# Third x load ahead of the first stack fills, unread products in the first score slots, one tile bound per expert behind its second tile

### Which function is being tuned?

```
x = x + xattn(layernorm(x), ctx, ctx)      # 32 x 256 tokens of 256 values, 16 heads of 16
x = x + ffn(layernorm(x))                  # 8 experts, the best 2 for each token

xattn:  qp, kp, vp = q @ wq.T + bq, k @ wk.T + bk, v @ wv.T + bv
        attn = softmax(qh @ kh.T / 4);  out = (attn @ vh) @ wo.T + bo
ffn:    gates from softmax(x @ Wg.T), top 2, renormalised
        h1, h3 = x @ (W1 + A1 B1) + b1, x @ (W3 + A3 B3) + b3
        y_e = (silu(h1) * h3) @ (W2 + A2 B2) + b2;  y = sum over the 2 experts of gate * y_e
```

### What does the change do?

Three edits. First, `load_x(2)` moves from step -1 to step -2 on SP, behind the unstack of pair 0's queries and ahead of the last four fills of block 0; `load_ctx(2)` stands behind block 1's fills, where it stood before. Second, in slots 0 to 4 of step 0 PE issues one unread product each, between the transposed and the plain scores. Third, each engine keeps the end of one expert's tiles as the beginning of the next one's, so that only one bound is read per expert, and it is read behind the second tile of the expert and no longer at the expert's first tile.

```diff
-WARM = dict(begin=20, keys=28, rows=20, slot=2, tail=4)
+WARM = dict(begin=20, keys=28, rows=20, slot=2, start=1, tail=4)
+STARTING = 5
...
             for q in STEPS:
-                if q > -2 and on(q + 3):
+                if q > -1 and on(q + 3):
                     load_x(q + 3)
                     load_ctx(q + 3)
...
                 if q == -2:
-                    for side in (1, 0):
-                        unstack(0, side)
-                        restack(0, (side,))
+                    unstack(0, 1)
+                    restack(0, (1,))
+                    unstack(0, 0)
+                    load_x(2)
+                    restack(0, (0,))
                     sp.wait_ge(stacked[0], 16 * STACK_DMAS)
                     restack(1)
+                    load_ctx(2)
...
                     if 0 <= q < NB:
                         col_scores(q * SLOTS + u)
+                    if q == 0 and u < STARTING and not fill_at(q, u):
+                        keep_warm(pv_bank, WARM["start"])
...
-    def bounds(engine, e):
-
-        return [engine.value_load(at["tile_start"][0:1, e + n:e + n + 1], min_val=EARLY * n,
-                                  max_val=MAX_TILES - EARLY + EARLY * n) for n in range(2)]
+    def end_of(engine, e):
+
+        return engine.value_load(at["tile_start"][0:1, e + 1:e + 2], min_val=EARLY * (e + 1),
+                                 max_val=MAX_TILES - EARLY * (EXPERTS - 1 - e))
 
     def later_tiles(engine, early_tile, tile):
 
         engine.wait_ge(table_ready, 3)
-        for e in range(EXPERTS):
-            first, last = bounds(engine, e)
-            for n in range(EARLY if e else 0):
+        last = end_of(engine, 0)
+        early_tile(HEAD, 0, HEAD)
+        with engine.Fori(EARLY, last) as T:
+            tile(T, 0)
+        for e in range(1, EXPERTS):
+            first = last
+            for n in range(EARLY):
                 early_tile(first + n, e, n)
-            if e == 0:
-                early_tile(HEAD, 0, HEAD)
+                if n == 1:
+                    last = end_of(engine, e)
             with engine.Fori(first + EARLY, last) as T:
                 tile(T, e)
```

### What did one profiled run look like?

One profiled execution on the slowest core, in us unless ns is written; L12 is line 12 of the kernel. 1 busy time (PEld: TensorE's weight loads), 2 busy tenths in 40 slices (PEclk: granted clock), 3 DMA queues, 4 the chain that ended last, 5 costly groups with the idle time before them and its releaser, 6 DMA issues.

```text
span 1311.3 us, 34655 instructions
## 1 busy us (share of the span) xinstructions
PE 1247.3 (95%) x11734; PEld 950.9 (73%) x11734; DVE 1028.2 (78%) x3006; ACT 812.0 (62%) x1698; POOL 584.2 (45%) x742
## 2 busy tenths in 40 slices
PE   8799999999999999999998789999999999999997
PEld 6566666766667666676566568888888888888886
DVE  3779999999999999998776767767776767777664
ACT  5268777787777877778566435545555545555443
POOL 6213345554455544545316644444444443444444
PEclk9999999999999999999899889999999999999998
DMA  6678557566575664765546455555565656544444
GB/s 203 126 187 191 110 147 161 131 158 127 147 171 123 155 138 132 170 131 118 99 140 154 107 128 98 91 82 95 98 95 85 102 74 97 85 59 66 65 67 57
DMA packets 179617, 156.33 MB, mean 119 GB/s; under 512 B 105929, under 2 KB 161273, under 8 KB 175353
## 3 DMA queue, kind: packets, MB, share of 16 engines
q1 hardware_dynamic: 153586, 119.29, 41.9%
q0 software_dynamic: 25872, 35.01, 16.1%
HBM read 69.01 MB, written 66.51 MB: 103 GB/s over the span
## 4 chain that ended last, share of the span: by engine, by line
PE 84%; DMA 4%; DVE 4%; issue 4%; ACT 2%; POOL 2%; SPq 1%; POOLq 0%; ACTq 0%; DVEq 0%
PE pv_bank L836 10%; PE st_bank L820 9%; PE bank L82 8%; PE s_bank L805 8%; PE bank L83 8%; PE bank L84 8%; PE s_bank L82 4%; PE s_bank L83 4%; PE s_bank L84 4%; PE pv_bank L82 3%; PE bank L726 2%; DMA out_y<-y_out,f_token 2%; PE st_bank L83 2%; PE pv_bank L84 2%; PE st_bank L84 2%
## 5 line engine op out<-in xcount | busy, mean ns | idle before, releaser
L1060 DVE TENSOR_REDUCE maxes<-s_bank 128x2 f32<-128x512 f32 x512 | 345.8, 684 | 63.2 <-PE s_bank L805 57.2
L915 ACT ACTIVATE expo<-st_bank 128x512 f32<-128x512 f32 x512 | 300.5, 597 | 65.7 <-PE st_bank L820 63.6
L1544 POOL DMA_INDIRECT out_y<-y_out,f_token x136 | 216.4, 1591 | 25.4 <-issue 13.7
L805 PE MATMUL s_bank<-stack 65*128 65x256 bf16 x1024 | 198.6, 275 | 7.7 <-DVE maxes L1060 5.7
L820 PE MATMUL st_bank<-stack 67*128 67x256 bf16 x1024 | 198.5, 275 | 3.5 <-ACT expo L915 3.3
L1543 POOL TENSOR_TENSOR f_hold<-ones 128x1 f32<-128x1 f32 x136 | 64.3, 473 | 288.1 <-ACT y_out L1693 288.1
L1693 ACT ACTIVATE y_out<-y_sum,gate 128x256 f32<-128x256 f32 x136 | 61.7, 500 | 165.3 <-DVE y_sum L1805 149.5
L1746 DVE TENSOR_TENSOR ct_hi<-vals,ct_hi 128x256 bf16<-128x256 f32 x272 | 114.3, 421 | 43.5 <-ACT ct_hi L1664 33.9
L1664 ACT CAST ct_hi<-vals 128x256 bf16<-128x256 f32 x272 | 109.0, 401 | 62.4 <-DVE vals L1740 62.3
L1740 DVE SCALAR_TENSOR_TENSOR vals<-s_bank,b,vals 128x256 f32<-128x256 f32 x146 | 67.8, 483 | 99.3 <-ACT vals L1659 99.1
L82 PE MATMUL s_bank<-xt_hi,stack 128*128 128x256 bf16 x504 | 137.5, 273 | 7.9 <-issue 7.9
(11 more groups left out here) (236 smaller groups left out, 3073.6 us busy)
## 6 DMA issues: line engine op xcount, KB each, us to landing
stack<-qk_scratch SPq DMA_DIRECT2D x256, 128.0 KB, 4.7
qk_scratch<-qk SPq DMA_DIRECT2D x32, 512.0 KB, 3.9
x<-in_x SPq DMA_DIRECT2D x16, 512.0 KB, 7.2
ctx_in<-in_ctx SPq DMA_DIRECT2D x16, 512.0 KB, 8.0
out_y<-x SPq DMA_DIRECT2D x32, 256.0 KB, 6.5
expo<-in_w_units SPq DMA_DIRECT2D x18, 256.0 KB, 3.4
x<-in_w_units SPq DMA_DIRECT2D x18, 256.0 KB, 3.0
expert_rows<-padding SPq DMA_DIRECT2D x14, 260.0 KB, 4.5
```

The lines of the kernel that those rows point to most:

```text
L805: ins = pe.matmul(s_bank[r % 2][:, n, :], stack[k][0:ROW_K, 0, h0 + n, a * P:(a + 1) * P], stack[k][0:ROW_K, 1, h0 + n, :], start=True, st ...
L915: act.activation(expo[:, s % E_RING], st_bank[s % 2][:], ACT.Exp, scale=SCALE).then_inc(exp_done, 1)
L1060: dve.tensor_reduce(maxes[:, t, h0:h0 + 2], s_bank[r % 2][:], AX_X, ALU.max).then_inc(max_done, 1)
L1544: pool.indirect_dma_start(out=dram["y"], out_offset=bass.IndirectOffsetOnAxis(ap=token[:, a:a + 1], axis=0), in_=y_out[:, a, :], in_offset ...
```

### How long did it take before?

| | |
|---|---|
| median of 3 runs (lowest, highest) | 1315.3 us (1313.84, 1320.32) |
| the profiled execution: its own time, its span | 1313.04 us, 1311.3 us |
| PE busy | 1247.3 us, 95% of the span |
| DVE, ACT, POOL busy | 1028.2, 812.0, 584.2 us |
| mean granted PE clock | 0.984 of full speed |

### Faster or slower?

The edit saved 1.1% of the run time.

| | before | after |
|---|---|---|
| median of the runs on the same chip | 1314.57 us (4 runs) | 1299.96 us (4 runs) |
| ratio, 95% interval | | 0.9886, 0.9856 to 0.9915 |
| span of the profiled execution | 1311.3 us | 1295.9 us |

The time fell by 1.1%, which is 15 us; 1301.0 was forecast. One of the four executions of the changed kernel took 5250.5 us, which no profile of this study explains: the median of the four counts it, the ratio does not, and the other three took 1297.65, 1297.78 and 1302.14.

A forecast was written before the change was run, and what follows sets the result against it. PE, busy for 95% of the span, was taken to bound the kernel. Terms of 5.2, 4.8 and 2.9 us, 12.9 together, off 1313.0 gave 1300.1; the median was put at 1301, range 1297 to 1307.

The forecast's parts named there:

- Term 1, the bounds: At the expert boundaries, one bound load fewer shortens seven PE pauses by 0.6 us each and tile 5's by 1.0: 5.2 us.
- the lead is the same: Behind the second tile, PE's load starts as far ahead of the last product as at the boundary, 0.3 us.
- It costs nothing elsewhere: In the expert stage, fewer bound loads cost ACT, DVE and SP nothing.
- the sign forecast for this term: Seven PE "issue" pauses at second tiles' ends, 0.3 to 0.4 us idle in place of 0.93; none at the boundaries.
- The rival on leaving the loop: Expert boundaries keep 1.1 us from loop exit and code fetch, the moved load adds 0.6: 1308.5 us; chance 0.06.
- Term 2, the x load: At the front, DVE's 3.8 us wait and 1.7 from half clock go, less 0.7 for late fills: 4.8 us.
- the 0.7 us for fills that come later: Block 0's fills land 0.7 us later because the x load shares their queue; bounds nothing to 2.86 us.
- The 2.6 us that the prediction worked out by that rule: Value of the x load's move if the fills can't overtake it and none of it fits into the engines' room.
- Term 3, the products: At the start of the transposed scores, five unread products keep PE's clock at 2.4 GHz: 2.9 us.
- I take 3.9 us for it: The 6.83 us at half clock behind the first transposed scores shrink to 3.9, limited by ACT's and DVE's work.
- The slower rival: PE's clock falls more in the attention's thin end, 655.49 to 730.58; 27 us at 1.2 GHz give 1320; chance 0.03.
- The part below 1308.7: Chance 0.91: forecast (0.6), one front term missing (0.2), both (0.1), half the failing bounds (0.06); 1308.7 is 0.5% from no change.

The follow-up runs named there:

- x_ahead_of_unstack: The changed kernel with the third x load issued ahead of the first pair's query unstack instead of behind it; ratio 0.9921 to the kernel before.
- ctx_too: The changed kernel with the third context load also issued right behind the third x load, ahead of the stack's fills; ratio 0.9900 to the kernel before.
- no_products: The changed kernel without the five unread products; ratio 0.9926 to the kernel before.
- products_alone: The kernel before with only the five unread products added in slots 0 to 4 of step 0; ratio 0.9989.
- warm_head: The changed kernel with PE's bound read inside the second tile and ten unread products ahead of a wait in tiles 2 to 4; 1294.63 us, ratio 0.9867.
- x_and_products: The changed kernel without its edit on the bounds, so two are read at every expert; 1305.39 us, ratio 0.9933 to the kernel before.
- bounds_alone: The kernel before with only the bounds changed, one load an expert behind its second tile; ratio 0.9961.
- x_alone: The kernel before with only the x load moved behind the unstack of pair 0's queries; ratio 0.9958.

### Why was the prediction right?

The forecast was 1301.0 with a range of 1297 to 1307; the medians of 1299.96 and 1299.80 lie 1.0 and 1.2 us below it. The hit is closer than the reasoning: for the profiled execution the sum gave 1300.1 and 1297.65 was measured; 2.4 us of the gain came from where the clock fell in a part that no term covers; and two errors inside term 1 cancelled. That part of it is luck.

- **Term 1, the bounds (5.2 us).** Right as a whole and in its mechanism: what counts is a load with its register instructions, 0.6 to 0.7 us, and the lead. Measured: 5.3 (4.3 behind tile 5, 1.0 at it). The 1.0 is this pair's: over all profiles tile 5's gap is 1.16 to 1.72 with two bounds and 0.61 to 0.87 with one, 0.75 apart in the mean. Two errors of size cancelled. The step "the lead is the same" was wrong: it is 0.55 us in straight code and 0.3 at the boundary, so the seven gaps gave 6.2 in place of 4.2 (0.89 each, a load and the difference of the leads, in place of 0.6). And the step "It costs nothing elsewhere" was wrong too, as it looked at ACT, DVE and SP only: 2.2 us were lost again in the last expert, behind POOL's late scatter (0.4 to 2.2 in the ten profiles without the pause), and that POOL starts it late was to be read in the trace of before. Nor did the sign forecast for this term come as written: an idle time of 0.3 to 0.4 us behind the second tile. The next product starts there 0.2 us later than a neighbour would, and the timeline shows no idle time there.
- **The rival on leaving the loop.** It fell: the gap at a boundary without a load is 0.11 us.
- **Term 2, the x load (4.8 us).** Measured 5.56. The wrong part is the 0.7 us for fills that come later: they came no later, and the first plain scores, forecast between 33.5 and 34.5, started at 33.21. I had weighed room in the DMA engines, where two other things decide: SP can't issue these fills before the unstack has landed (27.44), by when the load is nearly through, and the unstack stands ahead of the load in the queue. `x_ahead_of_unstack` turns the second around and loses 1.7 us; `ctx_too` takes away the first and loses 1.6. The rest is as forecast: PE's waits for the maxima went from 3.55, 0.86 and 0.26 us to 0.71 and 0.26, which is 3.7, and the stretch of 3.42 us at half clock is gone, 1.7 more.
- **The Trainium skill** ("DMA: Bandwidth & Descriptors", Queues, rings and completion order) on ring order: `x_ahead_of_unstack` and `ctx_too` agree with it in kind, with 1.7 and 1.6 us lost behind a load that was queued ahead, and the changed kernel shows where it doesn't bite: fills issued when the load was nearly through came no later. The section also says that a later descriptor may finish its write before an earlier one, so "can't overtake" was more than it states. The 2.6 us that the prediction worked out by that rule were too low.
- **Term 3, the products (2.9 us).** The mechanism is well supported but not shown, since the clock also held once without the products (`no_products`). The size was smaller: 2.10. The step "I take 3.9 us for it" mis-sized the part that had been at half clock; by the interval the whole shrank from 10.46 to 8.36. Of the 0.8 us by which that falls short of 2.9, 0.51 is a pause of PE for "issue" at 63.19 and 0.2 the products themselves.
- **The rest.** The sum of the three terms measured is 13.0, against 12.9. The spans differ by 15.4, and the 2.4 between come from where the clock fell in the middle. The way from the end of the interval to tile 5 goes by how long the clock is at half between 630 us and tile 5: 699.0 us long with 6.8 us of it (`products_alone`, `warm_head`), 701.4 with 17.1 (the changed kernel, `no_products`), 704.8 with 23.9 (before), 706.3 with 34.1 (`x_and_products`) and 710.2 with 37.5 (`bounds_alone`). With the products it is 701.6 on the average of ten, without them 705.2 of four, over ranges of 7.5 and 8.8 us: too few to tell an effect of the products from chance. The slower rival named this place rightly as the kernel's uncertain one, but the largest fall there was 37.5 us in all, and the profiled execution that had it (`bounds_alone`, 1312.45) was still no slower than the one before.
- **The chances.** The part below 1308.7 was put at 0.91; the chances that it names (0.6, 0.2, 0.1 and half of 0.06) add up to 0.93.

### What carries over to other kernels?

A bound that is read on an engine's own list cost its length less the lead that the engine's queue had there; where products were waiting in the queue, inside straight code and ahead of a group of them, it cost nothing that could be seen. A transfer moved ahead of others cost them nothing where the others were held up by something else, the transfer stood behind that something in the queue, and it was nearly through when they were issued; with twice the bytes the last condition failed. Before a regular pause is taken out, look what else ends within it: here a late scatter of another engine took 2 of 6 us back in the profiled execution.

### What did the runs show of the hardware?

- The same instructions at the same distance kept 2.4 GHz in one kernel and fell to 1.2 GHz for 6.83 us in another (`no_products` and `x_alone`, one profile each). With the five unread products the clock held there in all of ten profiles.
- Apart from the last one, which the end of the program cuts, the stretches at 1.2 GHz lasted 3.41, 6.83, 10.24, 13.65, 17.07 or 23.89 us in these profiles.
- A TENSOR_LOAD took 0.29 to 0.32 us on PE's sequencer, but 0.49 to 0.77 at the first one (tile 5), and in two of the four kernels that read two bounds there the second took 0.58 and 0.60 as well. A bound with its register instructions took 0.64 to 0.74 us behind tile 5, but for one of 0.82, one behind the other.
- A load of 512 KB behind the unstack landed 5.4 to 5.6 us after its issue and delayed the fills by nothing that could be seen; ahead of the unstack it cost 1.7 us.
